# A decoder layer on eight cores: state matmuls as 32x32 tiles, a scan out of PSUM, and a new order of the work

**Profiler page.** One profiled execution on the slowest core, in us unless ns is written; L12 is line 12 of the kernel. 1 busy time (PEld: TensorE's weight loads), 2 busy tenths in 40 slices (PEclk: granted clock), 3 DMA queues, 4 the chain that ended last, 5 costly groups with the idle time before them and its releaser, 6 DMA issues.

```text
span 196.3 us, 2639 instructions; the slowest of 8 cores (189.5 to 196.3 us)
## 1 busy us (share of the span) xinstructions
PE 180.1 (92%) x792; PEld 138.7 (71%) x792; DVE 148.9 (76%) x286; ACT 105.1 (54%) x251; POOL 108.0 (55%) x114
## 2 busy tenths in 40 slices
PE   7789999799998999999999999699999994967893
PEld 7678888389966886985686487589984463866451
DVE  2769987233799558999876899968997899699361
ACT  2232372999799571427996887497620042404310
POOL 7208766894589418907666699964200259552220
PEclk9998888888888888888888888678888887689999
DMA  6899997000000041000000000003000000000011
GB/s 144 233 325 308 361 210 166 34 0 0 3 2 0 0 172 45 0 0 0 2 0 5 0 0 0 0 0 94 13 3 0 2 0 0 5 0 0 2 53 53
DMA packets 3614, 10.97 MB, mean 56 GB/s; under 512 B 656, under 2 KB 1296, under 8 KB 2832
## 3 DMA queue, kind: packets, MB, share of 16 engines
q1 hardware_dynamic: 3600, 10.80, 19.0%
HBM read 10.28 MB, written 0.52 MB: 55 GB/s over the span
## 4 chain that ended last, share of the span: by engine, by line
PE 59%; DMA 12%; DVE 7%; POOL 6%; SPq 5%; issue 5%; ACT 3%; DVEq 0%; POOLq 0%; ACTq 0%
PE pj L801 20%; DMA rb_sb<-routb 12%; PE hs L813 8%; PE st L826 8%; PE st L840 8%; PE bk L851 6%; PE pj L908 2%; ACT norm L611 2%; POOL rstd L307 2%; PE bk L869 2%; SPq L279 1%; SPq L271 1%; POOL shift L312 1%; PE bk L898 1%; SPq L258 1%
## 5 line engine op out<-in xcount | busy, mean ns | idle before, releaser
L388 POOL TENSOR_TENSOR oT<-oT,muls 128x448 f32<-128x448 f32 (+6 forms) x28 | 24.0, 858 | 8.8 <-DVE muls L1169 6.9
L379 POOL TENSOR_TENSOR prod<-rT,kd 128x512 f32<-128x512 f32 (+6 forms) x28 | 24.3, 881 | 6.6 <-ACT kd L559 4.0
L1178 DVE TENSOR_TENSOR_SCAN states<-wscan,states 128x544 f32<-128x544 f32 x16 | 24.0, 1541 | 3.5 <-ACT states L596 3.5
L813 PE MATMUL hs<-prod,cc 128*128 128x512 f32 (+1 forms) x40 | 22.1, 663 | 3.7 <-issue 1.9
L559 ACT ACTIVATE kd<-kT,wpow 128x16 f32<-128x16 f32 (+5 forms) x96 | 24.0, 332 | 2.0 <-POOL prod L379 2.0
L307 POOL TENSOR_TENSOR rstd<-var,mhalf 128x1 f32<-128x1 f32 x14 | 9.8, 705 | 25.4 <-DVE var L1096 25.4
L840 PEld LDWEIGHTS st<-states,bdr 128*128 128x128 f32 x128 | 19.9, 229 | 3.8 <-issue 3.3
L1122 DVE SCALAR_TENSOR_TENSOR mix_sb<-xx,par,xnT 128x256 f32<-128x256 f32 x32 | 20.3, 699 | 2.2 <-PE pj L801 1.2
L826 PEld LDWEIGHTS st<-vexp,bdk 128*128 128x128 f32 x128 | 18.9, 223 | 2.7 <-issue 2.2
L840 PE MATMUL st<-states,bdr 128*128 128x128 f32 x128 | 20.4, 313 | 0.0
L1187 DVE SCALAR_TENSOR_TENSOR oi<-st,cc,oi 128x128 f32<-128x128 f32 x48 | 16.1, 345 | 5.3 <-ACT oi L603 4.3
(11 more groups left out here) (130 smaller groups left out, 307.9 us busy)
## 6 DMA issues: line engine op xcount, KB each, us to landing
x_sb<-x SPq DMA_DIRECT2D x4, 256.0 KB, 10.0
w_r<-wrT SPq DMA_DIRECT2D x1, 1024.0 KB, 8.2
w_k<-wkT SPq DMA_DIRECT2D x1, 1024.0 KB, 10.9
w_v<-wvT SPq DMA_DIRECT2D x1, 1024.0 KB, 14.5
w_g<-wgT SPq DMA_DIRECT2D x1, 1024.0 KB, 17.0
w_o<-woT SPq DMA_DIRECT2D x1, 1024.0 KB, 18.8
vctx<-ctxT SPq DMA_DIRECT2D x2, 512.0 KB, 10.3
w_r<-baseT SPq DMA_DIRECT2D x1, 1024.0 KB, 5.9
```

The costliest lines, as they stand in the source:

```text
L379: ins = tt(tile(prod[:, k % RING, a:z], L - d), chunks(rT[:, at(n)])[:, :, d:L], src, ALU.mult)
L388: tt(o[:, :, d:L], o[:, :, d:L], tile(muls[:, mul_ring(n, j) % RING, a:z], L - d), ALU.add).then_inc(added, 1)
L813: pe.matmul(hs[k % 2][:, 0:w], heads, prod[:, k % RING, 0:w], start=True, stop=True).then_inc(sum_done, 1)
L1178: dve.tensor_tensor_scan(rows, wscan[:, c, :], rows, 0.0, ALU.mult, ALU.add).then_inc(s_ready, 1)
```

**Starting point.**

| what | value |
|---|---|
| time, median of 3 | 201.49 us |
| span of the profiled execution, slowest core (core 5) | 196.3 us (the others 189.5 to 194.5) |
| TensorE busy | 180.1 us (92%), 792 matmuls |
| VectorE busy | 148.9 us (76%), 286 instructions |
| ScalarE busy | 105.1 us (54%), 251 instructions |
| GpSimd busy | 108.0 us (55%), 114 instructions |
| granted clock, core 5 and core 2 | 0.837 and 0.982 of full speed |
| `spread` on ScalarE, keys and queries | 9.8 us x16 and 9.8 us x16 |
| `fetch_states` on ScalarE | 10.2 us, x16 |
| `add_chunk` on VectorE | 16.1 us, x48 |
| chain that ended last, by engine | PE 59%, DMA 12%, DVE 7%, POOL 6%, SPq 5%, issue 5%, ACT 3% |

**Task.**

```python
def step(S, inp):                                   # attention, 16 heads of 32 channels
    r_t, k_t, v_t = inp
    kv = k_t[..., :, None] * v_t[..., None, :]
    o = jnp.einsum('bhi,bhij->bhj', r_t, S + u[None, :, :, None] * kv)
    S = w[None, :, :, None] * S + kv
    return (S, o)
...
y = o * g @ Wo.T
return (y - mu) * jax.lax.rsqrt(var + EPS) * ln_w + ln_b
...
y = (A * p + E * vt) / (A * q + E)                  # context, one step of its scan
...
result = jnp.einsum('bsd,od->bso', x, base_w) + base_b
top_vals, top_idx = jax.lax.top_k(probs, 2)
...
x = x + _L0_attn_ref(_layernorm(x, axis=-1), ...)
x = x + _L0_xattn_ref(4, 512, 512, L0_xattn_w, L0_xattn_u, _layernorm(x, axis=-1), ctx_2048)
x = x + _L0_ffn_ref(_layernorm(x, axis=-1), ...)
```

**Change tried.**

- The state matmuls use 32x32 pieces of TensorE's array: 32 rows (a head's or a channel group's partitions) by 32 columns, 128 columns moving. For each token tile `chunk_states` and `read_states` issue 64 matmuls each, in two pairs of 32, where each issued 32 of 128x128. No block-diagonal matrices are filled.
- The queries are brought into their new layout by 16 DMAs inside SBUF for each token tile (`turn_queries`).
- Keys and values are shifted by one chunk, so a tile's first state is added into PSUM by `seed_states`, and VectorE scans straight out of PSUM; `fetch_states`, `first_state`, `first_chunk` and `add_chunk` go. VectorE transposes the result out of PSUM and `join` picks each chunk's own part by its access pattern.
- The prefix is multiplied by `carry` as its normalised input is evacuated, so on cores with a first half it is zero. All four tiles are still computed.
- Position tables come from small matmuls, decay tables from ScalarE.
- In the tail, the norm ahead of the feed-forward is applied after its matmuls (`rstd` and a mean correction), the feed-forward's input is formed as transposed x1 plus the context's result, the norm ahead of the context moves to VectorE, and the router has fewer steps.
- Loads have semaphores of their own, and the order of the calls on every engine is new.

The diff, cut to its core:

```diff
+        rw_turned = sb("rw_turned", [P, H4, P])
+        vexp = sb("vexp", [P, NG, Q, D])
+        states = [sb(f"states{k}", [P, H4, D, NCH]) for k in range(2)]
+        oiT = sb("oiT", [P, KT, GT * Q * D])
...
+            def turn_queries(n):
+                sp.wait_ge(rw_ready, n + 1)
+                after(sp, in_full, PAIRS * n)
+                for c in range(KT):
+                    for h in range(H4):
+                        sp.dma_start(rw_turned[of_head(c), h, :], rw[of_head(h), c, :]).then_inc(rw_ld, 16)
...
+                elif u == 0:
+                    fn(xnT[:, :, 0:1], src[:, :, 1:2], ACT.Copy, scale=con["carry"]).then_inc(edge_ready, 1)
+                    fn(xnT[:, :, 1:1 + P], src, ACT.Copy, scale=con["carry"]).then_inc(xnT_ready, 1)
+                else:
+                    act.copy(xnT[:, :, T:T + 1], src[:, :, P - 1:P])
+                    fn(xnT[:, :, 1 + P:T], src[:, :, 0:P - 1], ACT.Copy, scale=con["carry"]).then_inc(xnT_ready, 1)
...
-            def spread(src, dst, ready):
...
-            def queries(n):
...
-            def fetch_states(n, c):
...
-            def first_chunk(n, c):
...
-            def normalise(k, n):
...
-            def own_logs(n):
-                act.wait_ge(tab_dve, 4)
+            def own_exp(n):
+                act.wait_ge(rate_ready, 4)
                 act.wait_ge(knT_full, n + 1)
                 for c in range(KT):
-                    ins = fn(own[:, n % 2, c], bk[n % 2][:, c * P:(c + 1) * P], ACT.Identity, bias=cbias[:, c:c + 1])
+                    ins = fn(own[:, n % 2, c], bk[n % 2][:, c * P:(c + 1) * P], ACT.Exp, bias=cbias[:, c:c + 1])
                 ins.then_inc(ol_ready, 1)
-            def own_exp(n):
-                act.wait_ge(dc_ready, main(n) + 1)
-                fn(own[:, n % 2], own[:, n % 2], ACT.Exp).then_inc(c_ready, 1)
...
-            def chunk_states(n, c):
-                pe.wait_ge(bdk_ready, n + 1)
+            def chunk_states(n, pair):
+                pe.wait_ge(ktok_ready, n + 1)
                 pe.wait_ge(vexp_ready, n + 1)
-                if c < BANKS:
-                    after(pe, oi_ready[c], chunk_adds(n, c))
+                if pair == 0:
+                    after(pe, oiT_ready, KT * n)
                 else:
-                    pe.wait_ge(sd_ready, KT * n + c - BANKS + 1)
+                    pe.wait_ge(s_ready, H4 * n + BANKS)
                 for g in range(GT):
-                    ins = pe.matmul(st4[c % BANKS][:, g], bdk[:, c * GT + g, :], vexp[:, c * GT + g], start=True, stop=True)
+                    for c in range(KT):
+                        for h in range(BANKS * pair, BANKS * pair + BANKS):
+                            at_k = (c * GT + g) * D
+                            ins = pe.matmul(st_kv[h % BANKS][of_head(c), Q * g:Q * g + Q, :],
+                                            ktok[of_head(h), at_k:at_k + D], vexp[of_head(h), c * GT + g],
+                                            start=True, stop=True)
                 ins.then_inc(ds_full, 1)
-            def read_states(n, c):
-                pe.wait_ge(bdr_ready, n + 1)
-                pe.wait_ge(s_ready, KT * n + c + 1)
-                if c < BANKS:
-                    pe.wait_ge(sd_ready, KT * n + c + BANKS + 1)
+            def read_states(n, pair):
+                pe.wait_ge(rw_ld, 16 * KT * H4 * (n + 1))
+                pe.wait_ge(s_ready, H4 * (n + 1))
+                if pair == 1:
+                    pe.wait_ge(oiT_ready, KT * n + BANKS)
+                for g in range(GT):
+                    for h in range(H4):
+                        for c in range(BANKS * pair, BANKS * pair + BANKS):
+                            ins = pe.matmul(st_o[c % BANKS][of_head(h), g], rw_turned[of_head(c), h, D * g:D * g + D],
+                                            states[n % 2][of_head(c), h, :, Q * g:Q * g + Q], start=True, stop=True)
+                ins.then_inc(in_full, 1)
...
+            def base_means():
+                pe.wait_ge(w_ld["base"], 16)
+                pe.wait_ge(edge_zero, 3)
+                pe.wait_ge(proj_ready["g"], TT * SEGS)
+                for k in range(KT):
+                    ins = pe.matmul(pj[0][:], mean_of[:], w_sb["base"][:, k, :], start=(k == 0), stop=(k == KT - 1))
+                ins.then_inc(bmean_full, 1)
+            def lora_means():
+                pe.wait_ge(a_ld, 16)
+                pe.wait_ge(edge_zero, 3)
+                pe.wait_ge(proj_ready["g"], TT * SEGS)
+                for k in range(KT):
+                    ins = pe.matmul(pj[1][:, 0:P + NE], mean_of[:], a_sb[:, k, :], start=(k == 0), stop=(k == KT - 1))
+                ins.then_inc(amean_full, 1)
+            def transpose_x1(n):
+                if n == FIRST_MAIN:
+                    pe.wait_ge(bmean_ready, 1)
+                else:
+                    pe.wait_ge(a_ready, 1)
+                pe.wait_ge(x1_ready, n + 1)
+                transposes(pj[n % 2], [cols(x_sb[:, n, :], c) for c in range(KT)]).then_inc(x1T_full, 1)
...
-            def first_state(n):
...
-            def add_chunk(n, c, q):
...
+            def seed_states(n, h):
+                by = w8_carry if n == FIRST_MAIN else w8
+                dve.wait_ge(w8_ready, 2)
+                dve.wait_ge(ds_full, PAIRS * n + h // BANKS + 1)
+                dve.wait_ge(s_ready, H4 * (n - 1) + h + 1)
+                first = st_kv[h % BANKS][:, 0, :]
+                stt(first, states[(n - 1) % 2][:, h, :, NCH - 1], by[:, h:h + 1], first, ALU.mult,
+                    ALU.add).then_inc(seeded, 1)
+            def scan_states(n, h):
+                dve.wait_ge(wscan_ready, h + 1)
+                dve.wait_ge(ds_full, PAIRS * n + h // BANKS + 1)
+                after(dve, seeded, H4 * (n - 1) + h + 1)
+                after(dve, in_full, PAIRS * (n - 1))
+                dve.tensor_tensor_scan(states[n % 2][:, h].rearrange("p j n -> p (j n)"), wscan[:, h, :],
+                                       st[h % BANKS][:], 0.0, ALU.mult, ALU.add).then_inc(s_ready, 1)
             def to_channels(n, c):
-                w = slice(c * P, (c + 1) * P)
-                dve.wait_ge(oi_ready[c % BANKS], chunk_adds(n, c) + Q - 1)
+                dve.wait_ge(in_full, PAIRS * n + c // BANKS + 1)
+                if n == 0:
+                    dve.wait_ge(ptab_full, TT)
                 after(dve, osum_ready, n)
-                dve.transpose(oiT[:, w], oi[:, w]).then_inc(oiT_ready, 1)
+                dve.transpose(oiT[:, c, :], st[c % BANKS][:]).then_inc(oiT_ready, 1)
             def join(n):
-                o = flat(oT[:, n % 2])
+                o = oT[:, n % 2].rearrange("p c t -> p (c t)").rearrange("p (g q l) -> p g q l", q=Q, l=L)
+                first = oiT[:, 0, 0:L]
+                own_chunk = bass.AP(first.tensor, first.offset, [first.ap[0], [Q * D, NG], [D + L, Q], [1, L]])
                 dve.wait_ge(added, ADDS * (n + 1))
                 dve.wait_ge(oiT_ready, KT * (n + 1))
-                tt(o, o, oiT[:], ALU.add).then_inc(osum_ready, 1)
+                tt(o, o, own_chunk, ALU.add).then_inc(osum_ready, 1)
...
+            def second_residual(n):
+                dve.wait_ge(x1T_full, main(n) + 1)
+                dve.wait_ge(yT_ready, main(n) + 1)
+                tt(flat(x2nT[:, n % 2]), pj[n % 2][:], flat(yv[:, n % 2]), ALU.add).then_inc(x2nT_ready, 1)
+            def centre_lora():
+                dve.wait_ge(amean_full, 1)
+                tt(a_sb[:], a_sb[:], pj[1][:, 0:P + NE].unsqueeze(1).broadcast_to([P, KT, P + NE]),
+                   ALU.subtract).then_inc(a_ready, 1)
...
+                mid, expert = mid_bank[n], con["expert"]
+                dve.wait_ge(rb_ld, 16)
                 dve.wait_ge(mid_full, main(n) + 1)
-                link(tt(lg[:], mid[:, P:P + NE], rb_sb[:], ALU.add))
+                dve.wait_ge(rstd_ready[3], main(n) + 1)
+                link(stt(lg[:], mid[:, P:P + NE], rstd[3][:, n:n + 1], rb_sb[:], ALU.mult, ALU.add))
                 settled()
                 link(dve.max(top8[:], lg[:]))
                 settled()
-                link(ts(lm[:], lg[:], top8[:, 0:1], None, ALU.subtract))
                 link(dve.max_index(at8[:], top8[:], lg[:]))
                 settled()
                 link(dve.tensor_copy(best[:], at8[:, 0:2]))
                 settled()
-                link(ts(hot[:], con["expert"], best[:, 0:1], None, ALU.is_equal))
+                dve.wait_ge(ex_ready, main(n) + 1)
+                link(ts(hot[:], expert, best[:, 1:2], second[:], ALU.is_equal, ALU.mult))
+                link(ts(gden[:], second[:], 1.0, 1.0 / SCALING, ALU.add, ALU.mult))
                 settled()
-                link(stt(hot[:], con["expert"], best[:, 1:2], hot[:], ALU.is_equal, ALU.add))
-                settled()
-                dve.wait_ge(ex_ready, main(n) + 1)
-                link(tt(ex[:], ex[:], hot[:], ALU.mult))
-                settled()
```

(97 more changed lines are left out.)

895 lines of the change are left out of this document (409 added, 486 removed).

**Predicted.** The prediction took TensorE to bound the kernel from the first projections to about 152 us. From 201.5 us it took 10 (middle), 12 (tail) and 2 (start), giving 177.5 us; it predicted 177 us, range 163 to 191.

**Effect.** Run time went down by 16.0%.

The changed kernel takes 0.840 of the time before (95% interval 0.833 to 0.847): 201.1 us before (median of 6 runs), 168.5 and 168.7 us in the two runs of the changed kernel in which the cores' clocks and spans agreed. Of its other four runs, three had cores at a clock near 0.85 and took 178.1 to 180.4 us, one took 169.9 us with one die 2% longer than the other, and comparisons leave these four out. That last one is the profiled execution, with a span of 167.8 us on its slowest core, core 3.

What follows compares the result with a forecast made beforehand.

Steps and rivals of the forecast that it cites:

- TensorE as the bound: First projections to about 152 us: TensorE bounds the kernel, busy 40.0 of 40 and 40.1 of 42 us in two windows.
- The middle as TensorE's list alone: Middle: relieving ScalarE and VectorE is worth little by itself; TensorE's shorter list, less added work and waits, gives minus 10 us.
- 2 us of new waits: Middle: part of the matmul saving turns into waits for VectorE's scans and the queries' DMAs, say 2 us.
- The size of the small matmuls: State matmuls, middle: 256 taking 34 us become 512 at 0.04 us, 20 us together, taking 14 us off the chain.
- The rival, no overlap at all: State matmuls: 512 at 0.133 us take 68 us instead of 34, kernel about 221 us; slower by over 1% given 0.06.
- Added work: Middle: new small matmuls for means and tables give back about 2 us.
- The tail: Shift, normalisation and evacuation steps leave both tiles' chains, half the feed-forward starts earlier, the router is shorter: minus 12 us.
- A start that waits for no small load: Kernel start: no longer waiting for all small loads gives minus 2 us.

**Why the prediction was right, and where it fell short.**

The prediction gave 177 us with a range of 163 to 191 us and 0.91 for faster. The kernel ran in 0.840 of 201.1 us, 168.9 us: inside the range, with a gain of 32 us where 24 were forecast. That it came so close is in part luck, as errors of opposite sign offset each other: 10 us were forecast for the middle, 12 for the tail and 2 for the start, and on cores of like clock the middle gained 19.1 us, the tail 8.0 us, and the start lost 0.9 us.

**The main cause.** TensorE's list in the middle (from the first projection to the last reading of the states) became shorter, and in the new order of calls it has almost no gaps. On cores of like clock the span fell from 189.5 to 163.3 us, and 19.1 of these 26.2 us lie in the middle: TensorE's busy time fell there by 8.8 us and its idle time by 10.3 us. The state matmuls themselves fell from 35.3 to 18.8 us, because small matmuls on different 32x32 pieces overlap: 17 ns an instruction, and 66 ns when the same piece is used four times in a row, which made the changed kernel 52 us slower. In the new order this time counts in full: with the small matmuls issued twice, one core's TensorE was busy 17.2 us longer and its span grew by 17.8 us (the kernel took about 22 us more). The new order also needs free helpers: with copies and additions like those that ScalarE and VectorE had done for the states put back, the changed kernel took 35 to 41 us longer, and TensorE's idle time in the stage grew from 4.9 to 26.2 us.

**Which part of the change took the 10.3 us of waits away is open.** 8.4 us of them stood ahead of the head sums (4.9 us behind GpSimd's products), and none of them ahead of the state matmuls (4.1 us before, 4.0 us after). In the old order they did not shrink when work was left out: they were 11.0 us with half of the state matmuls gone, and 11.7 us with most of the filling and adding gone as well. That speaks for the order of calls, but GpSimd's own work fell too (busy 85.9 to 68.3 us in the middle), and no run has the new order alone.

**TensorE as the bound: half right.** The prediction read it from a core at a clock of 0.81, busy 40.0 of 40 us. On a core at 0.98 of the same execution TensorE idled 15.2 of 131.2 us. With half of the state matmuls left out of the kernel before, it gained 2.5 us, where 128 instructions at the prediction's own 0.133 us are 17 us.

**The middle as TensorE's list alone: the step that failed.** The prediction said that what the change takes from ScalarE and VectorE is worth little by itself. With most of the filling and adding left out of the kernel before, the time was indeed 200.9 against 201.3 us, though cores at full clock were some 3 to 4 us shorter. But from this it took the middle to gain only what TensorE's list loses. The list lost 8.8 us, and waits of 10.3 us went as well. The prediction had no term for these, and even added 2 us of new waits.

**The size of the small matmuls: right sum, wrong parts.** It took 512 at 0.04 us, 20 us; there are 1024 instructions (two for each of 512 calls) at 17 ns, 17.3 us on the chain. 16.5 us less busy were measured where 14 were forecast. The rival, no overlap at all, was put at 68 us for 512 at 0.133 us. With the same piece used four times in a row the 1024 take 66 ns each, 68 us, and the kernel 220.7 us, where the prediction said 221. That match is luck: the count was half of the real one and the price double, and at 66 ns instructions of about 270 ns still overlap.

**Added work: mis-sized.** 2 us were forecast for tables and means. The middle took on 3.1 us of these (2.0 and 1.1) and the third output projection, 3.7 us, which left the tail.

**The tail: right steps, too large a sum.** 12 us were forecast, and the tail fell from 47.95 to 39.96 us, by 8.0 us; 3.7 us of TensorE's work in it only moved to the middle, and what that was worth to the tail was not tested. Taking the norm out of the way of the feed-forward's input is the one step of the tail that was tested: putting it back cost 4.5 us. The tail is now mostly VectorE's list, busy 34.9 of 40.0 us, with two reciprocals of 3.3 us that the change left as they were.

**A start that waits for no small load: wrong.** 2 us were forecast, and on cores of like clock the first projection begins 0.9 us later (11.20 against 10.33 us). With one such load made apart in the kernel before, nothing changed (ratio 0.998, 0.994 to 1.002): the idle time of 4.5 us behind it, ahead of an early head sum, was GpSimd's own order. In the changed kernel that gap is gone, as another projection stands ahead of the first head sums.

**Not in the prediction: the clock.** In 19 of 20 executions of the kernel before beside the experiments some cores ran at a mean clock near 0.83 and set the time, 200.5 to 202.6 us; the one in which all cores ran at 0.947 or more took 196.4 us. The changed kernel's 168.6 us come from executions with all cores at 0.959 or more. So by that one execution some 5 of the 32 us are cores that kept their clock, and 28 us are the gain at a like clock. Why the changed kernel keeps it more often was not tested; half the state matmuls gone did not bring it (each of its four executions had cores at 0.81 to 0.83), and even in the changed kernel three of six executions had cores near 0.85 (178.1 to 180.4 us). The Trainium skill, "TensorE: Matmul & The Clock Gate", Part 1, tells of a peak-current limit that takes a die to 13/16 of the clock (0.8125) once three of its cores run dense matmuls. The level agrees with the 0.81 that core 5 of the kernel before held in the middle; the extent does not, as cores 4 and 5 ran at a mean of 0.84 while 6 and 7 of the same die had 0.964.

**What to carry to other kernels.**

Read the bound on more than one core: a core with a lowered clock shows TensorE full where a core at full clock shows waits, and only what both lose will move the time. When TensorE, its feeders and the order of calls are all near the bound, cutting one of them shows almost nothing (2.5 us for half of the state matmuls, 0.4 us for most of the filling and adding), and both together 4.7 us, where the whole change with its new order gave 32. If small matmuls replace padded large ones, let each call go to another piece of the array than the one before: here the loop order alone was worth a factor of 4 in their pace and 52 us.

**What was not expected of the hardware.**

The clock at the start. The changed kernel does its warming matmuls ahead of the first transposes, so TensorE is idle 2.1 to 3.2 us before the first projection. On three of eight cores the clock then fell. Windows of the changed kernel's core 3 (window, length, busy us of TensorE, its weight loads, VectorE, ScalarE and GpSimd with the number of instructions, then clock, DMA share and GB/s):

```profile
9.00:12.00 3.00, 0.44 (x1) 0.44 (x2) 2.37 (x5) 0.01 (x1) 0.00 (x0) 0.80 1.00 331
12.00:15.00 3.00, 3.00 (x8) 2.37 (x8) 0.00 (x0) 0.00 (x0) 0.00 (x0) 0.50 0.88 291
15.00:18.00 3.00, 3.00 (x9) 2.37 (x9) 0.00 (x0) 0.00 (x0) 0.00 (x0) 0.56 0.93 291
18.00:21.00 3.00, 3.00 (x16) 2.64 (x15) 1.85 (x6) 2.45 (x12) 0.00 (x0) 1.00 1.04 367
```

After a gap of 3.23 us the granted clock is 0.50 in one window and 0.56 in the next (0.50 is the level of 1.2 GHz), and 8 or 9 matmuls fit in 3 us where 16 do at 2.4 GHz. The r projection on core 3 and on core 0:

```profile
11.56 10.16 PE L808 MATMUL pj<-mix_sb,w_r 128*128 128x256 f32 x32 [3.23 <-DVE mix_sb L1134]
```

```profile
11.20 7.14 PE L808 MATMUL pj<-mix_sb,w_r 128*128 128x256 f32 x32 [2.43 <-DVE mix_sb L1134]
```

That is 3.0 us on the core that is the slowest of the execution. The length of the gap alone does not tell them apart: 2.43 us cost core 0 nothing, and 2.31 us cost core 5 1.7 us (8.83 us for the same matmuls). In the kernel before, 16 of the warming matmuls stand between the transposes and the first projection.

The small matmuls on one piece are faster than the large ones, too: 66 ns an instruction (64 in 4.25 us) against 113 ns (16 in 1.80 us, core 2 of the kernel before), both at a granted clock of 1.00, with the same 128 moving columns; their weights are 32 columns and 32 rows instead of 128. Which of the two makes the difference was not tested.
